# Routed experts, end of the tile loop: two banks for turned activations, eight result scatters in flight, seven result places

### Which function is being tuned?

```python
x = x + _L1_ffn_ref(_layernorm(x, axis=-1), ...)
# in it, flat is (2048, 256), E = 32, K = 4, I = 128
scores = jnp.sqrt(jax.nn.softplus(flat @ router_w.T))
_, idx = jax.lax.top_k(scores + expert_bias, K)
topv = jnp.take_along_axis(scores, idx, axis=1)
topv = topv / (topv.sum(axis=-1, keepdims=True) + 1e-20)
probs = jnp.zeros((T, E), flat.dtype).at[jnp.arange(T)[:, None], idx].set(topv)
out = sum over e of probs[:, e, None] * _clamped_swiglu(flat, gate_w[e], up_w[e], down_w[e])
out = out + _clamped_swiglu(flat, shared_gate_w, shared_up_w, shared_down_w)
# _clamped_swiglu: silu(clip(x @ wg.T, -7, 7)) * clip(x @ wu.T, -7, 7) @ wd.T
```

### What was edited?

- Turns from tile 63 on alternate between `po` and a second bank, `banks.tiles[2]` (`pob(n)`); the small routing products of step 57 move into that bank.
- In steps after NT the turn comes ahead of the down product; up to step NT the order is the old one.
- NY = 7 places: the two tiles `xnD` join.
- The scatters of the last NS = 8 tiles each have a semaphore of their own (`d_sc`), and GpSimd no longer waits for scatters between them.
- Padding rows have 8 sets instead of 4 (in `expert_rows`, `y_rows`, and what is loaded to fill them).

```diff
-DUMP = 512
+PADS = 8
+DUMP = 128 * PADS
...
-        y = [tk[:, 0, :], tk[:, 1, :], xnA[0][:, :], xnB[0][:, :], xnC[0][:, :]]
+        y = [tk[:, 0, :], tk[:, 1, :], xnA[0][:, :], xnB[0][:, :], xnC[0][:, :], xnD[0][:, :], xnD[1][:, :]]
...
+        def pob(n):
+            return banks.tiles[2] if n > 62 and n % 2 else po
...
+        def landed(n):
+            i = n - (NT - NS)
+            return (d_y[n % 4], 16 * (n // 4 + 1)) if i < 0 else (d_sc[i], 16 * (SC[i] + 1))
...
+            def turn_steps(t):
+                for n in at(t, 4, 1, NT):
+                    if n == 0:
+                        pe.wait_ge(s_oT, NB)
+                    if n == 63:
+                        pe.wait_ge(s_tm, 4)
+                    pe.wait_ge(s_h2, n + 1)
+                    pe.transpose(pob(n)[:, 0:128], th[n % 3][:, 0, :], ident).then_inc(s_hP, 1)
+
+            def tile_steps(t):
+                if t > NT:
+                    turn_steps(t)
+                    down_steps(t)
+                    return
...
+                down_steps(t)
...
-                for n in at(t, 4, 1, NT):
-                    if n == 0:
-                        pe.wait_ge(s_oT, NB)
-                    pe.wait_ge(s_h2, n + 1)
-                    pe.transpose(po[:, 0:128], th[n % 3][:, 0, :], ident).then_inc(s_hP, 1)
+                turn_steps(t)
...
-                    act.activation(hT[n % 2], po[:, 0:128], ACT.Copy).then_inc(s_hT, 1)
+                    act.activation(hT[n % 2], pob(n)[:, 0:128], ACT.Copy).then_inc(s_hT, 1)
...
                     if n >= NY:
-                        act.wait_ge(d_y[(n - NY) % 4], 16 * ((n - NY) // 4 + 1))
+                        act.wait_ge(*landed(n - NY))
...
-                    in_=y[n % NY], in_offset=None).then_inc(d_y[n % 4], 16)
-                if 3 <= n < NT - 1:
-                    pool.wait_ge(d_y[(n - 3) % 4], 16 * ((n - 3) // 4 + 1))
+                    in_=y[n % NY], in_offset=None).then_inc(landed(n)[0], 16)
+                if 3 <= n < NT - NS + 3:
+                    pool.wait_ge(*landed(n - 3))
                     pool.sem_inc(s_st, 1)
...
-            sp.dma_start(stage[:, 0:4, :], a_pad).then_inc(d_id, 16)
+            sp.dma_start(stage[:, 0:PADS, :], a_pad).then_inc(d_id, 16)
...
-                                 stage[:, e % 4, :].unsqueeze(1).broadcast_to((128, NB, ROW))).then_inc(d_zero, 16)
+                                 stage[:, e % PADS, :].unsqueeze(1).broadcast_to((128, NB, ROW))).then_inc(d_zero, 16)
```

More of the change, by code:

```diff
@@ L268, in build @@
         Xd = nc.dram_tensor("xn_rows", (KT, NB * 128, ROW), F32, kind="Internal").ap()
-        Xf = nc.dram_tensor("expert_rows", (((NE * NB + 4) * 128) * ROW,), F32, kind="Internal").ap()
+        Xf = nc.dram_tensor("expert_rows", (((NE * NB + PADS) * 128) * ROW,), F32, kind="Internal").ap()
         Xs = Xf.rearrange("(r d) -> r d", d=ROW)
@@ L352, in tensor_program, with down_steps @@
             base = {}
[L354 to L359, removed]
+            def down_steps(t):
                 for n in at(t, 5, 1, NT):
@@ L370, in tile_steps @@
                     i.then_inc(s_yp, 1)
+            def turn_steps(t):
[11 more added lines that the diff above has]
+                    return
+                if t < NT:
+                    m = int(t >= EARLY)
+                    i, w = t - EARLY * m, (NWE, NWL)[m]
+                    field = (words[m][i % w] >> 5 * (i // w)) & 31
+                    base[t] = [pe.snap(field * 768, min_val=0, max_val=768 * (NE - 1))]
+                down_steps(t)
                 for n in at(t, 0, 1, NT):
@@ L386, in tile_steps @@
                         pe.wait_ge(d_in[0], 64)
+                        pe.wait_ge(s_regs, 4)
+                        pe.wait_ge(s_acc, NB)
                         for j in range(4):
-                            i = pe.matmul(p[:, 256 + 64 * j:320 + 64 * j], turn[:, 128 * j:128 * j + 128], tk[:, 5, 192:256],
-                                          start=True, stop=True)
+                            i = pe.matmul(banks.tiles[2][:, 64 * j:64 * j + 64], turn[:, 128 * j:128 * j + 128],
+                                          tk[:, 5, 192:256], start=True, stop=True)
                         i.then_inc(s_t5, 1)
-                    if n == 59:
-                        pe.wait_ge(s_tm, 4)
                     pe.wait_ge(d_g[n % 4], 16 * Q * (n // 4 + 1))
@@ L735, in tile_steps @@
                     dve.tensor_reduce(th4[0:4, 4:5], xbanks[0][0:4, 256:384], AX.X, ALU.max).then_inc(s_tm, 1)
[L736 to L741, removed]
                 if t == 51:
@@ L809, in tile_steps @@
                                       ALU.mult).then_inc(s_routed, 1)
+                if t == 59:
+                    dve.wait_ge(s_t5, 3)
+                    dve.tensor_tensor(picked, banks.tiles[2][:, 0:256].rearrange("p (j b k) -> p j b k", j=4, k=KT),
+                                      choice.unsqueeze(1).unsqueeze(1).broadcast_to((128, 4, NB, KT)), ALU.mult).then_inc(s_tm, 1)
+                    dve.wait_ge(s_tm, 4)
                 if t == 60:
@@ L1107, in vector_program @@
                     dve.wait_ge(*own.now())
-                    dve.tensor_scalar(eq[:, 1, :], eq[:, 0, :], 1.0 / 512, -(NE * NB / 4.0 + 0.375), ALU.mult, ALU.add)\
+                    dve.tensor_scalar(eq[:, 1, :], eq[:, 0, :], 1.0 / DUMP, -(NE * NB / PADS + 0.5 - 0.5 / PADS), ALU.mult, ALU.add)\
                         .then_inc(*own.up())
@@ L1114, in vector_program @@
                     dve.wait_ge(*own.now())
-                    dve.scalar_tensor_tensor(out=rw_[:, 0, :], in0=eq[:, 1, :], scalar=-512.0, in1=eq[:, 0, :],
+                    dve.scalar_tensor_tensor(out=rw_[:, 0, :], in0=eq[:, 1, :], scalar=-float(DUMP), in1=eq[:, 0, :],
                                              op0=ALU.mult, op1=ALU.add).then_inc(s_rw, 1)
@@ L1182, in tile_steps @@
                 for n in at(t, 5, 1, NT):
+                    if n == NY - 2:
+                        act.wait_ge(s_xnT["D"], NB)
+                    if NY - 2 <= n < NY:
+                        act.wait_ge(d_xn[n - NY + 2], 8 * NB)
                     if n >= NY:
-                        act.wait_ge(d_y[(n - NY) % 4], 16 * ((n - NY) // 4 + 1))
+                        act.wait_ge(*landed(n - NY))
                     act.wait_ge(s_yp, n + 1)
@@ L1343, in scalar_program @@
                     tile_steps(i)
-            act.wait_ge(s_st, NT - 4)
-            for n in range(NT - 4, NT):
-                act.wait_ge(d_y[n % 4], 16 * (n // 4 + 1))
+            act.wait_ge(s_st, NT - NS)
+            for n in range(NT - NS, NT):
+                act.wait_ge(*landed(n))
                 act.sem_inc(s_st, 1)
@@ L1473, in sync_program @@
             sp.wait_ge(d_id, 16)
-            sp.dma_start(stage[:, 0:4, :], a_pad).then_inc(d_id, 16)
+            sp.dma_start(stage[:, 0:PADS, :], a_pad).then_inc(d_id, 16)
             sp.wait_ge(d_id, 32)
-            sp.dma_start(Xs[NE * NB * 128:(NE * NB + 4) * 128, :].rearrange("(c p) d -> p c d", p=128),
-                         stage[:, 0:4, :]).then_inc(d_zero, 16)
+            sp.dma_start(Xs[NE * NB * 128:(NE * NB + PADS) * 128, :].rearrange("(c p) d -> p c d", p=128),
+                         stage[:, 0:PADS, :]).then_inc(d_zero, 16)
             for t in range(TICKS):
@@ L1525, in sync_program @@
                         sp.wait_ge(s_ix, n - NX + 1)
-                    r = sp.snap(half[n - n0], min_val=0, max_val=NE * NB * 128 + 384)
+                    r = sp.snap(half[n - n0], min_val=0, max_val=NE * NB * 128 + DUMP - 128)
                     sp.dma_start(rows_of(n)[:, 0:257], Xs[bass.ds(r, U), 0:257]).then_inc(d_g[n % 4], 16)
@@ L1613 @@
     dest = np.zeros((KT * NB * 128, ROW - 256), np.int32)
-    dest[:, 0] = 512 + np.arange(KT * NB * 128).reshape(KT, 128, NB).transpose(0, 2, 1).reshape(-1)
+    dest[:, 0] = DUMP + np.arange(KT * NB * 128).reshape(KT, 128, NB).transpose(0, 2, 1).reshape(-1)
     mix = np.concatenate([pid[:, None] % KT == np.arange(KT), pid[:, None] // KT == np.arange(32),
                           *(pid[:, None] == 32 * j + pid[None, :] // KT for j in range(4))], 1).astype(f)
-    pad = np.zeros((128, 4, ROW), np.int32)
-    pad[:, :, 256] = 128 * np.arange(4)[None, :] + pid[:, None]
+    pad = np.zeros((128, PADS, ROW), np.int32)
+    pad[:, :, 256] = 128 * np.arange(PADS)[None, :] + pid[:, None]
     arrays = {"in_x": np.ascontiguousarray(I["x"]), "in_ctxT": ctxT, "in_tk": tk,
```

### What did one profiled run look like?

One profiled execution on the slowest core, in us unless ns is written; L12 is line 12 of the kernel. 1 busy time (PEld: TensorE's weight loads), 2 busy tenths in 40 slices (PEclk: granted clock), 3 DMA queues, 4 the chain that ended last, 5 costly groups with the idle time before them and its releaser, 6 DMA issues.

```text
span 665.0 us, 14801 instructions
## 1 busy us (share of the span) xinstructions
PE 583.7 (88%) x4205; PEld 469.8 (71%) x4205; DVE 439.8 (66%) x1449; ACT 385.2 (58%) x1133; POOL 372.8 (56%) x527
## 2 busy tenths in 40 slices
PE   1588899999998899997999789877689999999995
PEld 1487877787777687786787557655467788788873
DVE  1646656677766977666866675658395778867663
ACT  2002366756677656786656895675444666666661
POOL 7847847548357357389653542635147556565552
PEclk9999999999999999999999997989599999999999
DMA  7999999999999999323234593788654655555897
GB/s 259 282 146 336 335 334 334 334 334 318 321 314 321 316 322 314 94 81 106 90 98 135 179 325 118 221 276 300 203 156 144 185 161 160 152 152 161 244 404 271
DMA packets 129741, 155.17 MB, mean 233 GB/s; under 512 B 15264, under 2 KB 116768, under 8 KB 129408
## 3 DMA queue, kind: packets, MB, share of 16 engines
q1 hardware_dynamic: 111536, 122.63, 62.2%
q0 software_dynamic: 7632, 20.98, 8.4%
q10 hardware_dynamic: 10496, 10.62, 5.1%
HBM read 54.06 MB, written 100.28 MB: 232 GB/s over the span
## 4 chain that ended last, share of the span: by engine, by line
PE 65%; DVE 14%; POOL 7%; ACT 6%; issue 5%; DMA 2%; ACTq 0%; SPq 0%; POOLq 0%; DVEq 0%
PE ps L410 11%; PE pc L673 11%; PE pS L368 6%; PE pS L653 4%; POOL arena L1427 4%; PE ps L455 3%; PE ps L639 3%; PE po L624 2%; PE ps L482 2%; PE ps L508 2%; PE ps L516 2%; PE ps L585 2%; PE ps L499 2%; PE ps L495 1%; PE po L400 1%
## 5 line engine op out<-in xcount | busy, mean ns | idle before, releaser
L673 PE MATMUL pc<-arena,tk 128*128 128x128 f32 x768 | 107.6, 293 | 13.3 <-POOL arena L1427 7.3
L673 PEld LDWEIGHTS pc<-arena,tk 128*128 128x128 f32 x768 | 95.9, 200 | 25.4 <-issue 13.2
L410 PE MATMUL ps<-arena,work 128*128 x380 | 99.8, 386 | 1.4 <-ACT work L1181 1.4
L1427 POOL TENSOR_TENSOR arena<-arena 128x512 f32<-128x512 f32 x64 | 90.4, 1426 | 19.0 <-ACT arena L1227 18.8
L1441 POOL DMA_INDIRECT expert_rows<-stage,ixl x64 | 63.9, 998 | 37.7 <-DVE ixl L1062 19.5
L1294 ACT ACTIVATE work<-pS,work 128x128 f32<-128x128 f32 x256 | 72.4, 368 | 4.5 <-DVE work L964 4.5
L410 PEld LDWEIGHTS ps<-arena,work 128*128 128x128 f32 x380 | 65.9, 194 | 7.1 <-issue 1.8
L1171 ACT ACTIVATE tk<-work 128x128 f32<-128x128 f32 x95 | 29.4, 310 | 60.3 <-DVE work L751 55.2
L368 PE MATMUL pS<-arena,tk 128*128 x190 | 60.0, 398 | 3.5 <-ACT tk L1176 3.4
L751 DVE TENSOR_SCALAR work<-ps 128x256 f32<-128x256 f32 x95 | 40.1, 422 | 33.2 <-PE ps L410 32.6
L964 DVE TENSOR_REDUCE work<-pS 128x4 f32<-128x512 f32 x64 | 43.8, 685 | 26.4 <-PE pS L653 26.4
(11 more groups left out here) (324 smaller groups left out, 1455.9 us busy)
## 6 DMA issues: line engine op xcount, KB each, us to landing
expert_rows<-stage SPq DMA_DIRECT2D x32, 2080.0 KB, 21.6
arena<-in_w SPq DMA_DIRECT2D x16, 768.0 KB, 7.2
work<-expert_rows SPq DMA_DIRECT2D x87, 128.5 KB
stage<-xn_rows SPq DMA_DIRECT2D x64, 130.0 KB, 2.9
xn_rows<-xnD ACTq DMA_DIRECT2D x16, 512.0 KB, 7.9
arena<-y_rows SPq DMA_DIRECT2D x12, 512.0 KB
tk<-in_tk SPq DMA_DIRECT2D x1, 2048.0 KB, 9.6
work<-y_rows SPq DMA_DIRECT2D x4, 512.0 KB, 10.1
```

The costliest lines, as they stand in the source:

```text
L410: i = pe.matmul(p[U * k:U * k + U, 0:256], xgT[n % 3][:, 128 * c + U * k:128 * c + U * k + U], arena[:, 256 * c:][:, bass.ds(e, 256)], sta ...
L673: i = pe.matmul(pv, tk[:, h, 128 * d:128 * d + 128], kvv[:, ci, :, :].rearrange("p b (i h j) -> p (b i) h j", i=8, h=8)[:, :, hl, :], star ...
L1427: pool.tensor_tensor(kv[kk % 4][:, c, half, :].rearrange("p (i h j) -> p i h j", h=8, i=8), i0, i1, ALU.mult).then_inc(s_kv, 1)
```

### What were the times without the change?

| what | value |
|---|---|
| time, 3 runs | 669.77 us median (669.5 to 671.5) |
| profiled execution | 667.12 us, its span 665.0 us |
| PE, DVE, ACT, POOL busy in the span | 583.7, 439.8, 385.2, 372.8 us |
| chain that ended last | PE 65%, DVE 14%, POOL 7%, ACT 6% |
| result scatters (line 1365) | last one issued at 655.4 us |
| mixing products (line 691) | from 653.27 us |

### What happened to the run time?

Run time stayed within half a per cent, down by 0.39%.

The change makes the kernel faster: 667.52 us median (665.07 to 671.02, 20 runs) against 671.34 us (667.63 to 675.65, 20 runs). The ratio is 0.9961 (95% interval 0.9943 to 0.998), which is 2.6 us, with 1.3 to 3.8 us as its interval. It is not the quotient of the two medians, which would be 0.9943, at the edge of the interval.

The account below looks back on a forecast made before the run. TensorE was taken to bound the loop body, so only the drain could gain: 1.35 us from the earlier last turn plus 0.1 from seven places, about 1.45 us, giving 668.3 us, with 8 in 10 for 666.9 to 669.8.

Parts of the forecast that it names:

- The body of the loop can't gain: Tile loop, 600 to 625 us: TensorE is busy all 25.00 us in unchanged order, so the change can't shorten it.
- The last turn moves up by 1.3 to 1.4 us: Drain after the last gate-and-up product: turn first and two banks start the last turn at 649.3 to 649.4, not 650.71.
- The split of the sum: Drain of the loop: 1.35 us from the earlier last turn plus 0.1 from seven places, about 1.45 us.
- The mixing and all behind it move up with it: End of the drain: last down product, last copy and mixing products all move up with the last turn, 1.3 to 1.4 us.
- The feared limit: Drain, full DMA engines: freer scatters push result gathers back 2 to 3 us, mixing waits, end about 672 us; no separate chance.
- Wider padding: About half a megabyte more read and as much written, early, in stretches taken not to be on the path.

### Why the prediction came out right, and where it was wrong

**The size of the gain.** The prediction said 668.3 us for a kernel that had 669.77, 1.45 us less, and gave within 0.3% as the likeliest class (0.66; faster by more, 0.25). Measured were 667.52 against 671.34 us, a ratio of 0.9961 (0.9943 to 0.998). The direction was right, and the forecast gain (0.2%) lies inside the interval, at its small end; but the ratio is faster by 0.4%, or 2.6 us, outside the class that was held likeliest. That the time of 667.52 us fell inside the range forecast (666.9 to 669.8) is in part luck: the start was a median of three runs, 1.6 us below that of twenty, and the larger gain made up for it. Fitted to one mean granted clock, the whole change takes 668.34 us and the kernel before 669.66 us, 1.3 ± 0.4 us less. The runs of the change had a mean clock of 0.9686, and 55 runs of before that list theirs had 0.9656, which at 3.3 us for each 0.01 is another 1.0 us; the 20 runs of before in the result list no clock, so what is left of the difference can't be divided further. How much of the 1.0 us belongs to the change stays open: in two of three traces of the kernel before the clock fell to 0.50 in the drain and the first 32 mixing products took 3.62 and 3.33 us instead of 1.94, and in no trace with the turn first and seven places did it; but filling TensorE's idle time in the old drain gave a ratio of 0.9997 (0.997 to 1.0023), and the kernel before itself had mean clocks of 0.9639 and 0.9680 in two sets of runs.

**The body of the loop can't gain: right.** TensorE is busy 25.00 of 25.00 us from 600 to 625 us in both traces.

**The last turn moves up by 1.3 to 1.4 us: right as a piece of the trace.** From the last gate-and-up product to the mixing the drain of the loop took 6.89 us in the first trace of before and 5.48 or 5.49 us in all four traces with the turn first and seven places, 1.4 us less. Two more traces of before took 8.77 and 7.34 us, so against them it is 1.9 to 3.3 us.

**The split of the sum was wrong.** The prediction gave 1.35 us to the turn order and 0.1 to 0.2 us to the seven places. It took the 0.61 us by which one copy waited as the price of having five places. It is no constant: other executions with five places show waits of 1.39, 1.79, 2.35 and 2.59 us for a scatter to land, and 7.34 to 9.05 us from the last gate-and-up product to the mixing. The last copy can't start before the scatter of five tiles back has landed, so a shorter chain alone runs into that scatter. With the turn order and two banks alone the kernel took 668.98 us, at equal clock 0.4 ± 0.5 us more than before; with the seven places, scatters in flight and padding alone it took 669.39 us, at equal clock 1.3 ± 0.6 us less, as much as the whole change. The main cause of the gain, as far as it is seen at equal clock, is therefore the seven result places. The cleanest pair shows it: with the turn order, four scatters in flight and four sets of padding, going from five places to seven took the level from 670.06 to 668.67 us, 1.4 ± 0.7 us less. With seven places a copy waits for the scatter of seven tiles back instead of five, and in every trace with seven the last copy waited for TensorE, not for a scatter. That the 1.4 us comes by way of this shorter wait is argued from single traces and not shown: with the places alone the one trace took 20.1 us from the last gate-and-up product to the end, no less than the three of before (18.6, 21.0, 19.6).

Two things limit the split. The ratios as they stand don't show it: the turn order alone had 0.9971 (0.995 to 0.9992), which is faster than before, and the places alone 0.9963 (0.993 to 0.9995). And the comparison at equal clock leaves out what a fall of the clock in the drain costs. It fell in two of three traces of before and in those of the turn order alone and of the places alone, and in none of the four with both. So it isn't shown that the turn order is worth nothing; what it brings at equal clock on top of the places is 0.0 ± 0.7 us.

**"The mixing and all behind it move up with it" was wrong.** This step took the output stores for the end of the program. GpSimd's last instruction, a DRAIN, ends 8.1 to 8.5 us after it has issued its last scatter. After the change that is at 665.5 us, where SyncE, behind the output stores, is ready at 663.9; in a second trace of the same kernel it is 667.3 against 665.9, and with four scatters in flight 663.8 against 661.5. In the first trace of before GpSimd was last too, by 0.5 us (664.8 against 664.3), so there was little room from the start; in the two others of before, whose mixing ran at the lower clock, SyncE was last by over 1 us. So in the traces with both parts of the change the last padding tiles' scatters hold the end. With the last five scatters left out the kernel took 665.75 us, at equal clock 1.65 ± 0.6 us less than the whole change; GpSimd was done at 656.3, SyncE at 660.8, and the end came 16.3 us after the last gate-and-up product instead of 19.0 and 18.4. Part of this is the DMA traffic that was left out as well; the runs don't part the two. At equal clock the two errors offset each other: the places brought more than was credited to them and the turn order less. That the sum of 1.45 us comes near the 1.3 us measured there is luck.

**The feared limit didn't come.** The gathers of results didn't become what the mixing waits for, though the DMA share was 1.04 from 651 to 652 us: the mixing started 0.31 us after the last copy (651.52 + 0.38 to 652.21), as before the change. Wider padding and more scatters in flight, taken together, show no cost at equal clock: 668.34 us with them and 668.67 us without, a difference within what the fit can tell.

**The clock and the length of a scatter.** The Trainium skill (TensorE: Matmul & The Clock Gate, "HAM oscillation — how this bites in real kernels") tells of kernels whose waits let TensorE's clock drop, so that the next work starts cold. Two of the three traces of before agree, with a granted clock of 0.50 (1.2 GHz) and 3.62 and 3.33 us against 1.94 us for the same products, but what this is worth in the timed runs isn't shown. The Trainium skill (DMA: Bandwidth & Descriptors, "Anatomy of one DMA — SWDGE (gpsimd) path") fits 2.0 us plus bytes over 436 GB/s, by which a 128 KB scatter is estimated at 2.3 us; on full DMA engines here one took 6.30 us, so the measurement decides.

### What carries over to other kernels?

Ask of the last buffers of a loop not how long a copy waited for one in a single trace, but how late a transfer from several tiles back can land on full DMA engines; the wait for it went from 0.61 to 2.59 us from one execution to the next. Where two waits end side by side, price each of the two changes alone before adding them up. When kernels are compared at equal clock, ask first whether the change itself moves the clock. And look for who is last at the end of the program: here GpSimd closed some 8 us after its last scatter, so scatters of padding at the very end held a kernel whose results were already stored.

### What was unexpected?

GpSimd's closing DRAIN ends 8.4 to 8.5 us after its last scatter in the traces of before and after and 8.1 us where the last scatters are left out; ScalarE's and SyncE's take 8 and 7 ns. It is in no chain of waits and no busy time, only in the rows of the program's last instructions.

The granted clock fell to 0.50 in the drain of two traces of an unchanged kernel and not in a third, and the same 32 products took 3.62, 3.33 and 1.94 us.
